# Setup block and attention block of an attention-and-experts kernel joined into one, with their work interleaved

## The chip, the core and the metric

The kernel runs on one core of a Trainium2 chip. That core has a matrix engine (TensorE, PE in the rows; PEld is its weight load), VectorE (DVE), ScalarE (ACT), GpSimd (POOL) and a queue engine (SyncE, SP) that issues most DMAs. Each engine runs its own list of instructions in order; they meet at semaphores. The metric is device time in microseconds, the median of several runs. The trace is one execution taken by the hardware profiler, with times in us from the first instruction.

## The reference, cut to what matters

```python
xn = ln(x, g_norm)                                   # x: 4 x 1024 x 512
q  = l2norm((xn @ Wq) as 16 heads of 64) * q_scale
kv = xn @ Wkv                                        # one K and one V head, 64 wide each
k  = l2norm(concat(null_k, k)) * k_scale             # null k, v come from cond_64
v  = concat(null_v, v)
pos = arange(-n + 1, n)[:, None]                     # the position network
h = silu(ln(pos @ w0 + b0, g0))
h = silu(ln(h @ w1 + b1, g1))
bias = (h @ w2 + b2)[i - j + n - 1]                  # one row of bias for each head
attn = softmax(q @ k * 8 + bias, causal and masked)  # + null column with its own bias
x1 = x + ln((attn @ v) @ Wout, g_out)
out = experts(x1)          # router logits from x1 and cond_64; top 2 of 8 experts, shared expert
```

All data are float32. Products that feed the softmax or the router are made from a high and a low part of each operand (three matmuls for one), so each weight matrix is split into a rounded part (`...h`) and the rest (`...l`).

## The kernel before

The program has three blocks with a barrier of all engines between them: `setup`, `attention`, `experts`. Only the first two are touched.

`setup` (from line 148) runs the position network on 1024 positions as 8 chunks of 128 rows (`h`, lines 352 to 391). Layer 1: VectorE makes `h` (L354) and its statistics (L368 to L373), ScalarE the first guess of the inverse root (L252, L254), VectorE refines it (lines 46 to 49) and applies mean and gain (L377), ScalarE applies Silu (L258), TensorE transposes `h` (L287), VectorE and ScalarE copy the halves out (L389, L264). Then the product with `w1` (L298), chunk by chunk, whose bias add and statistics VectorE does (L361, L365) with other small work beside them in `side(c)`. The second norm goes as the first, then the product with `w2` (L308). Beside this, ScalarE splits Wout and Wq (`Woh` L250, `Wqh` L268), GpSimd multiplies Wq by the null key (`wprod` L224) and makes `Wol` (L227), VectorE scales Wq and Wkv by the norm's gain (L341), sums `wprod` to the null columns (L394), and makes `Wql` (L403) and `Wkvl`. The split Wq goes back to DRAM (`wq_parts`), the exponentials of the bias rows too (`bias_rows`). The block ends when SyncE has seen all of these writes land.

`attention` starts with batch 0's rows of x (`xtok`, two loads of 1 MB): statistics (L1163), normalisation (L1180), transposes of 8 tiles of 128 rows (`T`, L943), split into `xnTh` (L723) and `xnTl` (L1186), then K and V of all 8 tiles in three groups (`kv`, L951; 36, 36 and 24 matmuls of 144 columns), Q for the first head pair (`Q`, L899), K transposed (`kT`), and from there the windows: for each of 4 batches, 4 groups of 2 head pairs, 10 steps each, of scores (L853), exp (L660), weighting by the bias exponentials `EB` (L1094) and values (L876). Tables (`PE_Q`, `ACT_Q`, `DVE_D`, ...) name the side work that stands beside each step: projections of the next head pairs, normalisation, and the next batch's K and V. `EB` has two buffers, filled by SyncE from `bias_rows`, one head pair each.

The order on each engine is the order in which the code is written; nothing is reordered. The lines that set the end of the setup are

```python
sp.wait_ge(s_bex, 48)
sp.wait_ge(s_wqd, 128)      # all writes of the setup have landed; then the block's barrier
...
x_load(0, 1)                # attention: first instruction of SyncE
x_load(0, 0)
```

Of the kernel before, what the change touches and what calls it, by code (L numbers as in the profile page):

```python
# [5 lines left out]
P = 128  # L6
F32 = mybir.dt.float32
# [8 lines left out]
H, DH = 16, 64  # L16
# [35 lines left out]
def arena(nc, sb):  # L52
# [17 lines left out]
    place("Woh", [P, 8, D], F32R)  # L70
    place("Wol", [P, 8, D], F32R)
# [18 lines left out]
    free = at[0]  # L90
    place("xnTh", [P, KD, S], F32R)
    place("xnTl", [P, KD, S], F32R)
    place("AO", [P, 8, S])
# [9 lines left out]
    place("V3", [P, NT, 3 * DH])  # L103
# [3 lines left out]
    place("rs0", [P, S])  # L107
    place("den", [P, S])

    at[0] = free  # L110
    for n in ("w0", "b0", "g0", "b1", "g1"):
        place("row_" + n, [P, D])
    place("gn", [P, KD])
    place("w1", [P, KD, D])
    place("w2", [P, KD, H])
    place("h", [P, NT, D])
    place("hT", [P, KD, S])
    place("W", [P, KD, KVC + KVW])
    place("Wqh", [P, KD, KVC], F32R)
    place("Wql", [P, KD, KVC], F32R)  # L120
    place("wo", [P, 8, D])
    place("wprod", [P, H, DH], offset=w)
    place("cond", [P, B * DH])
    place("wg", [P, NE, DH])
    place("wgp", [P, NE, DH])
    place("brow", [H, P + S])
    place("braw", [H, S])
    place("pos", [P, NT])
    place("flip", [P, P], offset=q)
    place("vh", [P, DH], F32R, offset=q + 512)  # L130
    place("vl", [P, DH], offset=q + 768)
    place("selt", [P, DH], offset=q + 1024)
    place("sel1", [P, 4], offset=q + 1280)
    place("st", [P, NT, 6])
    place("mv", [P, NT, 2])
    for n in ("ve", "y0", "nt", "rs"):
        place("s_" + n, [P, NT])
    for n in ("qs", "ks", "c2", "kn"):
        place("s_" + n, [P, DH])
    place("ss", [P, 4])  # L140
    place("maskf", [P, NTT])
    place("hcol", [H, 8])
    sb["mask8"] = nc.alloc_sbuf_tensor_at("mask8", [P, NTT], mybir.dt.uint8, offset=at[0])

def setup(nc, a, sb, dr, sem):

    with ExitStack() as ctx:
        def psum(name, shape):
            return ctx.enter_context(nc.psum_tensor(name, shape, F32))  # L150

        rows = {n: sb["row_" + n] for n in ("w0", "b0", "g0", "b1", "g1")}
        gn, w1, w2, h, hT, W, Wqh, Wql, wo, wprod, cond, wg, wgp, brow, braw, pos, st, mv, ss, maskf, mask8, hcol = (
            sb[n] for n in ("gn", "w1", "w2", "h", "hT", "W", "Wqh", "Wql", "wo", "wprod", "cond", "wg", "wgp", "brow",
                            "braw", "pos", "st", "mv", "ss", "maskf", "mask8", "hcol"))
        ve, y0, nt, rs, qs, ks, c2, kn = (sb["s_" + n] for n in ("ve", "y0", "nt", "rs", "qs", "ks", "c2", "kn"))
        pA = [psum(f"pA{i}", [P, 512]) for i in range(4)]
        pB = psum("pB", [H, 2, 512])
        pM = psum("pM", [P, NTT])

        s_rows, s_w, s_cond, s_x = sem("s_rows"), sem("s_w"), sem("s_cond"), sem("s_x")
        s_id, s_dve, s_var, s_y0 = sem("s_id"), sem("s_dvec"), sem("s_svar"), sem("s_sy0")
        s_z, s_silu, s_tr, s_ev, s_mm, s_mv = (sem("s_" + n) for n in ("z", "silu", "tr", "ev", "mm", "mmev"))
        s_b, s_bex, s_bx, s_kn = sem("s_b"), sem("s_bex"), sem("s_bx"), sem("s_kn")
        s_pw, s_dve2, s_hb = sem("s_pw"), sem("s_dve2"), sem("s_hb")
        s_kl, s_rs = sem("s_kl"), sem("s_rs")
        s_woh, s_wol, s_wqh, s_wql, s_wqd = sem("s_woh"), sem("s_wol"), sem("s_wqh"), sem("s_wql"), sem("s_wqd")
        s_kvw, s_kvh, s_mf, s_mr = sem("s_kvw"), sem("s_kvh"), sem("s_mf"), sem("s_mr")
        block = ctx.enter_context(nc.Block())

        def bcast(ap, n):

            return bass.AP(ap.tensor, ap.offset, [[0, P], [1, n]])

        @block.sync
        def _(sp):
            for n in ("w0", "b0"):
                sp.dma_start(rows[n][:], bcast(a[n], D)).then_inc(s_rows, 16)
            for n in ("g0", "b1", "g1"):
                sp.dma_start(rows[n][:], bcast(a[n], D)).then_inc(s_cond, 16)  # L180
            sp.dma_start(cond[:], bcast(a["cond"], B * DH)).then_inc(s_cond, 16)
            sp.dma_start(qs[:], bcast(a["q_scale"], DH)).then_inc(s_cond, 16)
            sp.dma_start(ks[:], bcast(a["k_scale"], DH)).then_inc(s_cond, 16)
            sp.dma_start(wg[:], bass.AP(a["wg"].tensor, 0, [[0, P], [DH, NE], [1, DH]])).then_inc(s_cond, 16)
            sp.dma_start(gn[:], a["g_norm"].rearrange("(k p) -> p k", p=P),
                         allow_slow_non_contiguous=True).then_inc(s_w, 16)
            sp.dma_start(W[:, :, 0:KVC], a["Wq"].rearrange("(k p) n -> p k n", p=P)).then_inc(s_w, 16)
            sp.dma_start(W[:, :, KVC:KVC + 2 * DH], a["Wkv"].rearrange("(k p) n -> p k n", p=P)).then_inc(s_w, 16)
# [1790 lines left out]
```

## Time and profile before

| | us |
|---|---|
| median of 3 runs (2314.01 to 2321.48) | 2315.57 |
| the profiled execution, device time | 2309.07 |
| its span, first to last instruction | 2307.3 |
| TensorE busy in the span | 2109.2 (91%) |
| VectorE busy | 1350.7 (59%) |
| ScalarE busy | 903.0 (39%) |
| GpSimd busy | 173.5 (8%) |

The profiled execution is 6.5 us below the median of the timed runs. The mean granted TensorE clock is 0.964 of full speed (2.4 GHz). In 40 slices of 58 us, TensorE's busy tenths are 3457 and then nines nearly throughout, with a 6 where attention ends and the experts begin: the low slices at the start are the setup and batch 0's preparation.
### The profile page before, as it was taken

Reading aid. Unit: us, or ns where it says so; the run is one execution under the profiler, and the core shown is the slowest. Engines: PE = TensorE matmul, PEld = TensorE weight load, DVE = VectorE, ACT = ScalarE, POOL = GpSimd, SP = SyncE. Lnnn points to the kernel's source line nnn. Section 1 sums busy time; section 2 is a strip of 40 time slices with the busy share of each in tenths; the row PEclk is TensorE's granted clock in tenths of the full one; section 3 lists DMA queues with packets and bytes.
Section 4 is the critical chain, followed back from the end, with each engine's and each line's share of the span. In section 5 each row is a group of like instructions: output and inputs, shape, how many; then the busy total and the mean of one; then the engine's idle time right before and its main releaser. Section 6 shows DMA issues by size and latency. Waiting matters only on the chain. (4 is left out here: it accounts for less than half of the span.)

```text
span 2307.3 us, 30885 instructions
## 1 busy us (share of the span) xinstructions
PE 2109.2 (91%) x10478; PEld 1448.5 (63%) x10479; DVE 1350.7 (59%) x2685; ACT 903.0 (39%) x1478; POOL 173.5 (8%) x205
## 2 busy tenths in 40 slices
PE   3457999999999999999999999966999999999998
PEld 1246666687666687666687666655875444444786
DVE  4735677776778776778776776665332222222466
ACT  2214555544655534565534555421112222222211
POOL 0300000000000000000000000014430000000354
PEclk9758999999999999999999999988999999999999
DMA  5124110125111025111024101035862222222576
GB/s 132 49 80 155 56 55 19 55 74 158 53 56 48 27 83 164 38 55 55 25 86 156 56 19 37 26 139 188 288 222 85 91 91 91 91 91 91 178 228 196
DMA packets 139071, 224.14 MB, mean 97 GB/s; under 512 B 19136, under 2 KB 68928, under 8 KB 136912
## 3 DMA queue, kind: packets, MB, share of 16 engines
q1 hardware_dynamic: 122256, 185.65, 24.8%
q0 software_dynamic: 10240, 33.56, 4.5%
q10 hardware_dynamic: 6464, 3.46, 0.6%
q8 instruction: 69, 1.13, 0.2%
q14 instruction: 42, 0.34, 0.0%
HBM read 142.87 MB, written 79.77 MB: 96 GB/s over the span
## 5 line engine op out<-in xcount | busy, mean ns | idle before, releaser
L876 PE MATMUL psV<-E,V 128*128 128x512 f32 (+3 forms) x1536 | 554.3, 494 | 0.0
L1094 DVE TENSOR_TENSOR E<-E,EB 128x1024 f32<-128x1024 f32 (+3 forms) x384 | 355.1, 955 | 113.0 <-ACT E L660 110.7
L660 ACT ACTIVATE E<-psS,negc 128x1024 f32<-128x1024 f32 (+1 forms) x320 | 323.5, 1022 | 196.9 <-PE psS L853 195.2
L876 PEld LDWEIGHTS psV<-E,V 128*128 128x128 f32 x1536 | 264.7, 190 | 181.3 <-issue 133.1
L1864 DVE TENSOR_TENSOR m_lh<-m_G,m_lh 128x256 f32<-128x256 f32 (+1 forms) x104 | 52.7, 507 | 357.8 <-ACT m_lh L1659 357.8
L1740 PE MATMUL m_G<-m_wgu,m_late 128*128 x576 | 259.1, 592 | 0.0
L853 PE MATMUL psS<-QT,KT 64*128 64x512 f32 (+3 forms) x2304 | 254.9, 358 | 0.9 <-ACT E L660 0.9
L853 PEld LDWEIGHTS psS<-QT,KT 64*128 64x128 f32 x2304 | 185.2, 186 | 63.6 <-issue 30.8
L1659 ACT ACTIVATE m_lh<-m_G 128x256 f32<-128x256 f32 (+1 forms) x104 | 46.7, 449 | 392.7 <-PE m_G L1740 216.5
L899 PE MATMUL psQ<-Wst,xnTh 128*128 128x256 f32 x896 | 186.9, 307 | 6.0 <-issue 5.2
L1740 PEld LDWEIGHTS m_G<-m_wgu,m_late 128*128 128x128 f32 x576 | 103.9, 190 | 103.3 <-issue 103.3
L899 PEld LDWEIGHTS psQ<-Wst,xnTh 128*128 128x128 f32 x896 | 143.4, 192 | 30.6 <-issue 27.1
L1769 PE MATMUL m_Y<-m_wd,m_late 128*128 x288 | 135.5, 593 | 0.0
L899 PE MATMUL psQ<-Wst,xnTl 128*128 128x256 f32 x448 | 126.8, 283 | 0.0
L1102 DVE COPY AO<-psV 64x512 f32<-64x512 f32 x128 | 88.1, 688 | 57.5 <-PE psV L876 56.2
L1580 POOL MEMSET credit<- 128x1 f32 x9 | 0.4, 98 | 1432.9 <-POOLq L563 1432.9
L872 PE MATMUL psV<-eT,sel 128*128 128x512 f32 x128 | 78.7, 614 | 11.7 <-DVE AO L1102 8.2
L899 PEld LDWEIGHTS psQ<-Wst,xnTl 128*128 128x128 f32 x448 | 85.9, 192 | 0.0
L988 PE MATMUL psS<-Woh,AOh 128*128 128x512 f32 x192 | 77.5, 404 | 1.4 <-DVE AOl L1230 1.4
L1124 DVE TENSOR_REDUCE small<-qn 128x8 f32<-128x512 f32 x64 | 43.7, 683 | 59.8 <-ACT qn L684 59.8
L1885 DVE COPY m_late<-m_H 128x256 f32<-128x256 f32 x72 | 30.6, 425 | 78.7 <-PE m_H L1753 78.7
L988 PE MATMUL psS<-Woh,AOl 128*128 128x512 f32 x192 | 75.8, 395 | 0.0
(310 smaller groups left out, 3457.8 us busy)
## 6 DMA issues: line engine op xcount, KB each, us to landing
EB<-bias_rows SPq DMA_DIRECT2D x32, 1024.0 KB, 5.6
sorted_rows<-zero SPq DMA_DIRECT2D x4, 4608.0 KB, 22.6
m_xq<-sorted_rows SPq DMA_DIRECT2D x72, 256.0 KB, 2.7
expert_rows<-m_yo SPq DMA_DIRECT2D x72, 256.0 KB, 2.0
Wst<-wq_parts SPq DMA_DIRECT2D x16, 1024.0 KB, 7.7
xtok<-in_x SPq DMA_DIRECT2D x8, 1024.0 KB, 8.6
xt<-in_x SPq DMA_DIRECT2D x32, 256.0 KB, 2.8
x_rows<-y SPq DMA_DIRECT2D x32, 256.0 KB, 2.0
```

Of the source, the lines that this page charges most:

```text
L660: act.activation(E[:, F % 4, :, 0:w], psS[F % 2][:, :, 0:w], ACT.Exp, bias=sb["negc"][:]).then_inc(e["exp_made"], 1)
L853: ins = pe.matmul(psS[F % 2][:, h, at:at + w], KT[rows, ks, j * P:(j + 1) * P], QT[rows, n % 2, qs, q:q + w], start=(s == 0), stop=(s == 2))
L872: pe.matmul(psV[:, h], sel[:, n % 2 * 2 + h], eT[:, 512 * c:512 * (c + 1)], start=True, stop=False, skip_group_check=True)
L876: ins = pe.matmul(psV[:, h, q - 512 * c:q - 512 * c + w], V3[:, j, DH * (1 - h):DH * (3 - h)], E[:, F % 4, h, at:at + w], start=False, sto ...
L899: ins = pe.matmul(q_bank(X)[:, 256 * i:256 * (i + 1)], xn_hl[x][:, k, t * P:(t + 1) * P], Wst[buf][:, w, k], start=(k + s == 0), stop=(k = ...
L988: ins = pe.matmul(y_bank(t), (AOh, AOl)[x][:, t % 2, g], (sb["Woh"], sb["Wol"])[w][:, g], start=(g + s == 0), stop=(g == 7 and s == 2))
L1094: ins = dve.tensor_tensor(E[:, F % 4, :, at:at + w], E[:, F % 4, :, at:at + w], EB[n % 2][:, :, q - P * j:q - P * j + w], ALU.mult)
L1102: ins = dve.tensor_copy(AO[rows, n % 8, 512 * c:512 * (c + 1)], psV[rows, h])
L1659: act.activation(lh[:, r % 2, 0:n], psG[r % 2][:, 0:n], ACT.Copy, scale=0.01).then_inc(e["t_made"], 1)
L1740: ins = pe.matmul(psG[u][:], xT[:, u, k, :], wgu[:, bass.ds(x, 1), k, :].rearrange("p a n -> p (a n)"), start=(k == 0), stop=(k == KD - 1))
L1769: ins = pe.matmul(psY[:], hT[:, u, k, :], wd[:, bass.ds(x, 1), k, :].rearrange("p a n -> p (a n)"), start=(k == 0), stop=(k == kh - 1))
L1864: dve.tensor_tensor(lh[:, u, 0:n], psG[u][:, 0:n], lh[:, u, 0:n], ALU.max).then_inc(e["l_made"], 1)
```

## The change

`setup` is gone as a function and as a block. Its instructions stand in the `attention` block, in the lists of each engine, between those of batch 0's preparation; the barrier between the two, SyncE's waits for all writes and one ScalarE table load go with it. In detail:

- Buffers: the setup's tiles lie over attention tiles that are not yet in use (`h` on `Woh`; `hT` and later `wo` on `Wol`; `W` and `Wql` on `AO`; `w1` on the second `EB` buffer). Waits guard each reuse.
- Loads: SyncE issues `w0`, `b0`, `g0`, half of x, Wq, the other half of x, and then the small loads with the mask nearly last. ScalarE issues 4 loads (w1, w2 and two columns) where it issued 10. Wout, g_out and the router's weight `wt` are loaded by SyncE after the network's last product, ahead of the second `EB` load.
- GpSimd makes only constants. VectorE multiplies `wprod` and makes `Wol`. The gain is no longer multiplied into W beforehand: the copies that split it take it as a scale.
- TensorE begins with the mask's flip, which waits for the mask on VectorE; batch 0's transposes `T` and its first K/V group stand between the network's steps.
- The group logits `glog` move into the first window, the split of Wout (4 pieces on ScalarE, 4 on VectorE) into the second group of head pairs.

TensorE's list before, from its first product to batch 0's first transposes (`pA`, `pM`, `pB` are the network's accumulators, `psQ` and `psT` those of attention):

```order
L287 MATMUL pA<-ident,h 128x128 x32
L298 MATMUL pA<-w_95,hT 128x512 x32
L304 MATMUL pM<-maskf,flip 128x32
L287 MATMUL pA<-ident,h 128x128 x32
L308 MATMUL pB<-hT,w_96 16x512 x8
L148 UNCONDITIONAL_BRANCH
L836 UNCONDITIONAL_BRANCH
L943 MATMUL psQ<-ident,xtok_70 128x128 x4
```

The block's end (L148) stood between the network's last product and the first transpose of x.

The same place of TensorE's list now (`psS` holds the network's accumulators, L729 is its transpose, L738 its product with w1, L857 is `T`, L867 is `kv`):

```order
L718 MATMUL psQ<-maskf,flip 128x32
L729 MATMUL psS<-ident,h 128x128 x32
L738 MATMUL psS<-w_101,hT 128x512 x32
L857 MATMUL psQ<-ident,xtok_70 128x128 x4
L857 MATMUL psT<-ident,xtok_70 128x128 x4
L729 MATMUL psS<-ident,h 128x128 x16
L857 MATMUL psQ<-ident,xtok_70 128x128 x4
L857 MATMUL psT<-ident,xtok_70 128x128 x4
L729 MATMUL psS<-ident,h 128x128 x16
L867 MATMUL psQ<-Wkvh,xnTh 128x144
```

The mask's flip is first, four tiles of x are transposed around the second norm, and the first K/V group follows the network's transposes directly; the product with w2 comes after it.

VectorE's list before, in the loop over the 8 chunks of the product with w1, from the third statistics to the sixth add:

```order
L365 BN_STATS st<-h 128x6
L361 TENSOR_TENSOR h<-pA,row_b_92 128x512
L341 TENSOR_SCALAR W<-W,gn 128x1152
L365 BN_STATS st<-h 128x6
L361 TENSOR_TENSOR h<-pA,row_b_92 128x512
L341 TENSOR_SCALAR W<-W,gn 128x1152
L346 TENSOR_TENSOR wgp<-wg,cond 128x512
L348 TENSOR_REDUCE glog<-wgp 128x8
L365 BN_STATS st<-h 128x6
L361 TENSOR_TENSOR h<-pA,row_b_92 128x512
```

Here the gain and the group logits stood beside add and statistics.

The same place now, in the loop's later chunks (L1359 is the add, L1378 the statistics, L1223 normalises x, L1090 makes `Wql`):

```order
L1359 TENSOR_TENSOR h<-psS,row_b_97 128x512
L1078 TENSOR_TENSOR wprod<-W,s_kn 128x1024
L1080 TENSOR_REDUCE W<-wprod 128x16
L1223 TENSOR_SCALAR xtok_70<-xtok_70,small 128x512 x4
L1378 BN_STATS st<-h 128x6
L1359 TENSOR_TENSOR h<-psS,row_b_97 128x512
L1090 SCALAR_TENSOR_TENSOR Wql<-W,gn,Wqh 128x1024 x2
L1378 BN_STATS st<-h 128x6
L1359 TENSOR_TENSOR h<-psS,row_b_97 128x512
L1090 SCALAR_TENSOR_TENSOR Wql<-W,gn,Wqh 128x1024 x2
L1378 BN_STATS st<-h 128x6
```

The null columns (chunks 2 to 5), four normalisations of x (chunk 5) and the whole of `Wql` (chunks 6 and 7) stand in the loop.

The core of the diff:

```diff
@@ SyncE
+            for n in ("w0", "b0"):
+                sp.dma_start(rows[n][:], bcast(a[n], D)).then_inc(s_rows, 16)
+            sp.dma_start(rows["g0"][:], bcast(a["g0"], D)).then_inc(s_gain, 16)
             x_load(0, 1)
+            sp.dma_start(W[:, :, 0:KVC], a["Wq"].rearrange("(k p) n -> p k n", p=P)).then_inc(s_W, 16)
             x_load(0, 0)
+            sp.dma_start(cond[:], bcast(a["cond"], B * DH)).then_inc(s_cond, 16)
...
+            sp.dma_start(mask8[:], a["mask"].rearrange("b (t p) -> p (b t)", p=P),
+                         allow_slow_non_contiguous=True).then_inc(s_mask, 16)
...
+            sp.wait_ge(s_wqd, 128)
             w_load(0, 0)
+            sp.wait_ge(s_bx, 2)
+            sp.dma_start(dr["bias"], brow[:]).then_inc(s_bex, 16)
...
             eb_load(0)
+            sp.dma_start(sb["enull"][:], bcast(dr["enull"], H)).then_inc(s_bex, 16)
             w_load(0, 1)
+            sp.wait_ge(s_mm, NT + 2)
+            sp.dma_start(wo[:], a["Wout"].rearrange("(k p) n -> p k n", p=P)).then_inc(s_wo, 16)
+            sp.dma_start(sb["gout"][:], bcast(a["g_out"], D)).then_inc(s_late, 16)
+            for k in range(KD):
+                sp.dma_start(sb["wtT"][:, k, :], bass.AP(a["wt"].tensor, k * P, [[1, P], [D, NE]]),
+                             allow_slow_non_contiguous=True).then_inc(s_late, 16)
@@ ScalarE
-            for i in range(2):
-                xy(0, i)
-            for o in range(8):
+            layer_root(0)
+            act.preload_act_table_set("silu_and_others")
+            silu(0)
+            for i in range(1, 8, 2):
+                hT_copy(0, i)
+            act.preload_act_table_set("natural_log_exp_and_others")
+            head_root()
+            xy(0, 0)
+            for k in range(KD):
+                wq_high(k)
+            for k in range(KD):
+                wkv_high(k)
+            xy(0, 1)
+            for o in range(2):
+                xh(0, o)
+            layer_root(1)
+            act.preload_act_table_set("silu_and_others")
+            silu(1)
...
+            bias_exp()
+            for o in range(6, 8):
                 xh(0, o)
@@ TensorE
+            turn_mask()
+            for i in range(8):
+                layer_T(0, i)
...
+            layer_1()
+            for o in range(2):
                 T(0, o)
-                if o == 3:
-                    kv(0, 0)
+            for i in range(4):
+                layer_T(1, i)
+            for o in range(2, 4):
+                T(0, o)
+            for i in range(4, 8):
+                layer_T(1, i)
+            kv(0, 0)
+            T(0, 4)
...
+            layer_2()
+            for o in range(5, 8):
+                T(0, o)
             for i in range(1, 3):
                 kv(0, i)
@@ VectorE
+            def null_columns(k):
+                dve.wait_ge(s_W, 32)
+                ch.link(dve.tensor_tensor(wprod[:], W[:, k, 0:KVC].rearrange("p (h d) -> p h d", h=H),
+                                          kn_[:].unsqueeze(1).to_broadcast([P, H, DH]), ALU.mult))
+                dve.tensor_reduce(W[:, k, KVC + 2 * DH:], wprod[:], AX.X, ALU.add).then_inc(s_pw, 1)
+                dve.wait_ge(s_pw, k + 1)
...
+            layer_gain(0)
+            head_scale()
+            for v in range(4):
+                xs(0, v)
+            xv(0, 0)
+            mask_float()
...
+            for c in range(NT):
+                dve.wait_ge(s_mm, c + 1)
+                dve.tensor_tensor(h[:, c, :], pA[c % 4], rows["b1"][:], ALU.add).then_inc(s_hb, 1)
...
+                if 2 <= c < 6:
+                    null_columns(c - 2)
+                if c == 5:
+                    for v in range(4):
+                        xn(0, v)
+                if c == 6:
+                    for k in range(2):
+                        wq_low(k)
+                if c == 7:
+                    for k in range(2, KD):
+                        wq_low(k)
+                dve.wait_ge(s_hb, c + 1)
+                ins = dve.bn_stats(mst[:, c, :], h[:, c, :])
+            ch.link(ins)
+            layer_gain(1)
+            for k in range(KD):
+                wkv_low(k)
+            for o in range(2):
                 xl(0, o)
-                if o == 3:
-                    kvc(0, 0)
+            for i in range(0, 4, 2):
+                hT_copy(1, i)
+            for o in range(2, 4):
+                xl(0, o)
+            for i in range(4, 8, 2):
+                hT_copy(1, i)
+            xr(0, 1)
+            for v in range(4, 8):
+                xn(0, v)
+            kvc(0, 0)
+            for o in range(4, 6):
+                xl(0, o)
+            bias_rows()
+            for o in range(6, 8):
+                xl(0, o)
+            null_selectors()
@@ tables of the windows
+ACT_WO = {(1, "end"): (("wo", 0),), (3, "end"): (("wo", 1),), (7, "end"): (("wo", 2),), (9, "mid"): (("wo", 3),)}
+DVE_WO = {(2, "pre"): (("wo", 0),), (4, "mid"): (("wo", 1),), (8, "mid"): (("wo", 2),), (9, "end"): (("wo", 3),)}
+DVE_GL = {(0, "pre"): (("glog", 0),), (0, "end"): (("glog", 1),), (1, "pre"): (("glog", 2),), (1, "mid"): (("glog", 3),)}
```

## Rows read from the trace of the kernel before

**Rows 1.** Stretches: PE, PEld, DVE, ACT, POOL busy us; granted clock; DMA share; GB/s.

```profile
0.00:37.39 37.39, 0.00 (x1) 0.05 (x2) 17.15 (x38) 5.69 (x9) 2.21 (x11) 1.00 0.81 203
37.39:71.72 34.33, 32.87 (x96) 16.97 (x96) 21.65 (x42) 9.77 (x12) 2.67 (x1) 1.00 0.00 1
71.72:124.50 52.78, 13.14 (x50) 7.22 (x50) 33.29 (x58) 15.96 (x24) 15.85 (x5) 0.66 0.25 81
124.50:159.80 35.30, 15.87 (x69) 13.72 (x69) 16.97 (x42) 6.43 (x13) 0.00 (x0) 0.50 0.26 90
159.80:172.66 12.86, 12.86 (x61) 12.86 (x61) 1.30 (x2) 0.23 (x1) 0.00 (x0) 0.50 0.00 0
172.66:209.96 37.30, 25.45 (x147) 22.33 (x146) 17.84 (x50) 11.12 (x26) 0.00 (x0) 0.73 0.49 161
```

**Rows 2.** Timeline to 44 us: start, us, engine, line, op, tiles, [idle before].

```profile
8.71 21.94 ACTq L238 DMA_DIRECT2D wtT<-in_L_cond_wt  x4
32.53 0.17 DVE L46 TENSOR_TENSOR s_nt<-s_y 128x8 f32<-128x8 f32 x1 [10.15 <-ACT s_y L254]
33.22 4.06 DVE L377 SCALAR_TENSOR_TENSOR h<-h,mv,row_g 128x512 f32<-128x512 f32 x6
34.68 5.02 ACT L258 ACTIVATE h<-h,s_rs 128x512 f32<-128x512 f32 x8
43.21 27.73 PE L298 MATMUL pA<-w,hT 128*128 128x512 f32 x64 [0.69 <-ACT hT L264]
```

**Rows 3.** VectorE to 210 us: line, shapes, count, busy us, mean ns, idle before.

```profile
L361 DVE TENSOR_TENSOR h<-pA,row_b 128x512 f32<-128x512 f32 x8 | 5.5, 692 | 9.5 <-PE pA L298 9.5
L394 DVE TENSOR_REDUCE W<-wprod 128x16 f32<-128x1024 f32 x4 | 4.9, 1220 | 7.4 <-POOL wprod L224 7.4
L403 DVE TENSOR_TENSOR Wql<-W,Wqh 128x1024 fp32r<-128x1024 f32 x4 | 4.6, 1204 | 0.0
L1180 DVE TENSOR_SCALAR xtok<-xtok,small 128x512 f32<-128x512 f32 x8 | 3.8, 542 | 0.1
```

**Rows 4.** Timeline of the network's second norm and last product, 73 to 94 us.

```profile
73.07 0.69 DVE L365 BATCH_NORM_STATS2 st<-h 128x6 f32<-128x512 f32 x1
76.73 1.28 ACT L258 ACT_TABLE_LOAD   x1 [1.60 <-DVE s_rs L49]
80.64 5.70 PE L287 MATMUL pA<-ident,h 128*128 128x128 f32 x32 [8.51 <-ACT h L258]
87.02 7.04 PE L308 MATMUL pB<-hT,w 128*16 128x512 f32 x16 [0.69 <-ACT hT L264]
```

**Rows 5.** Timeline of what followed the network, up to the first x rows.

```profile
98.81 8.81 POOL L227 TENSOR_TENSOR Wol<-wo,Woh 128x4096 fp32r<-128x4096 f32 x1
100.02 1.26 DVE L397 TENSOR_SCALAR braw<-pB,hcol 16x1024 f32<-16x1024 f32 x1
102.56 5.08 DVE L399 TENSOR_TENSOR hcol<-hcol 16x1 f32<-16x1 f32 x1
107.84 1.15 ACT L270 ACTIVATE brow<-braw,hcol 16x1024 f32<-16x1024 f32 x1 [15.79 <-DVE hcol L400]
130.24 2.88 DVE L1163 BATCH_NORM_STATS2 small<-xtok 128x6 f32<-128x512 f32 x4 [13.72 <-DMA xtok<-in_x]
```

**Rows 6.** TensorE timeline: K/V products of batch 0, then of batch 1.

```profile
159.78 0.49 PE L951 MATMUL psT<-Wkvh,xnTh 128*128 128x144 f32 x1 [0.39 <-DVE xnTl L1186]
...
454.13 0.27 PE L951 MATMUL psT<-Wkvl,xnTh 128*128 128x144 f32 x1
457.92 0.28 PE L951 MATMUL psT<-Wkvh,xnTl 128*128 128x144 f32 x1
```

**Rows 7.** Timeline of ScalarE: the first exp and the eleventh.

```profile
209.96 2.70 ACT L660 ACTIVATE E<-psS,negc 128x1024 f32<-128x1024 f32 x3
240.81 2.10 ACT L660 ACTIVATE E<-psS,negc 128x1024 f32<-128x1024 f32 x2
```

**Rows 8.** DMA issue: count, KB each, us from issue to landing.

```profile
mask<-in_mask_BxS_bf SPq DMA_DIRECT2D x1, 4.0 KB, 18.9
```

More of the change, by code:

```diff
@@ L106, in arena @@
     place("x1T", [P, 2, KD, P], offset=x + 12288)
[L107 to L122, printed above, removed]
@@ new lines, in arena, with packed @@
+    place("Wqh", [P, KD, KVC], F32R, offset=x)
+    place("w1", [P, KD, D], offset=e1)
+    place("wprod", [P, H, DH], offset=v3)
+    place("flip", [P, P], offset=q)
+    place("braw", [H, S], offset=d)
+    def packed(base, end, items):
+        for name, shape, *dt in items:
+            place(name, shape, *dt, offset=base)
+            size = 4
+            for n in shape[1:]:
+                size *= n
+            base += -(-size // 32) * 32
+        assert base <= end
+    packed(r, r + 4096, (("row_g1", [P, D]), ("cond", [P, B * DH]), ("vh", [P, DH], F32R), ("vl", [P, DH]), ("selt", [P, DH]),
+                         ("sel1", [P, 4])))
@@ L1004, in lg @@
             def lg(b, t):
+                if b == 0 and t == 0:
+                    pe.wait_ge(s_late, 80)
                 pe.wait_ge(e["x1T_copied"], 8 * b + t + 1)
@@ L1085, in _, with layer_gain @@
             ch = Chain(dve, cD)
+            def layer_gain(layer):
+                for c in range(NT):
+                    ins = dve.bn_aggr(mmv[:, c, :], mst[:, c, :])
+                ch.link(ins)
+                dve.tensor_scalar(mve[:], mmv[:, :, 1], LN_EPS, None, ALU.add).then_inc(s_var, 1)
+                gain = rows["g1" if layer else "g0"]
+                dve.wait_ge(s_g1 if layer else s_gain, 16)
+                for c in range(NT):
+                    dve.scalar_tensor_tensor(out=h[:, c, :], in0=h[:, c, :], scalar=mmv[:, c, 0:1], in1=gain[:],
+                                             op0=ALU.subtract, op1=ALU.mult).then_inc(s_z, 1)
+                    if c == 1:
+                        dve.wait_ge(s_var, layer + 1)
+                        dve.wait_ge(s_y0, 2 * layer + 2)
+                        newton(dve, ch, mrs[:], my0[:], mve[:], mnt[:], 1.0).then_inc(s_rs, 1)
@@ new lines, in wkv_low, with wq_low @@
+            def wkv_low(k):
+                dve.wait_ge(s_kvh, k + 1)
+                dve.scalar_tensor_tensor(out=sb["Wkvl"][:, k], in0=W[:, k, KVC:], scalar=gn[:, k:k + 1],
+                                         in1=hl(sb["Wkvh"][:, k]), op0=ALU.mult, op1=ALU.subtract).then_inc(s_kvl, 1)
+            def wq_low(k):
+                dve.wait_ge(s_wqh, k + 1)
+                dve.scalar_tensor_tensor(out=Wql[:, k, 0:KVC], in0=W[:, k, 0:KVC], scalar=gn[:, k:k + 1],
+                                         in1=hl(Wqh[:, k]), op0=ALU.mult, op1=ALU.subtract).then_inc(s_wql, 1)
@@ new lines, in _ @@
+            dve.wait_ge(s_rows, 32)
+            for c in range(NT):
+                ins = dve.scalar_tensor_tensor(out=h[:, c, :], in0=rows["w0"][:], scalar=pos[:, c:c + 1],
+                                               in1=rows["b0"][:], op0=ALU.mult, op1=ALU.add)
+            ch.link(ins)
+            for c in range(NT):
+                ins = dve.bn_stats(mst[:, c, :], h[:, c, :])
+            ch.link(ins)
+            layer_gain(0)
+            head_scale()
+            for v in range(4):
+                xs(0, v)
```

541 lines of the change are left out of this document (255 added, 286 removed).

## The prediction

> **What bounds the kernel now.** I read the page's 40 slices first: TensorE is at nine tenths or more from the fourth slice to the end, so only the first three slices, some 210 us, leave room. Then the stretches of these 210 us [rows 1]. The first exp of the windows starts at 209.96 [rows 7]; up to it TensorE is busy 100.2 of 210 us (the sum of its six stretches), and from 124.5 to 172.7 its granted clock is 0.50. No engine is full; what ends there is a chain over all of them. It has four parts: the network's first norm without any matmul, to 37.39; the product with w1, 27.73 us at full clock, beside which VectorE idles 9.5 us waiting for products [rows 2, 3]; from 71.72 to 124.50 the second norm, the product with w2, the weights' splitting and their way to DRAM; from 124.50 batch 0's x, of which no byte is asked for earlier, so VectorE idles 13.72 us for it [rows 5], and TensorE starts K and V in earnest at 159.78 [rows 6]. From there 12.9 us of K/V products and 37.3 us of Q, K transposed and the null column lead to the first exp. The change touches the chain up to 159.8. So I follow the new chain to the same K/V product (the group of tiles 0 to 2) and take the difference.
>
> **First norm.** Same loads first (w0, b0), so VectorE starts as before and is through the variance and the first two z at 22.38. ScalarE was then still issuing: the four wtT loads held it from 8.71 to 30.65, and VectorE waited 10.15 us for the root, until 32.53 [rows 2]. Now ScalarE issues four loads and has its table; the wait goes. VectorE's last z falls from 37.28 to 27.1. The Silu table, loaded on the path before (1.28 us, the kind in [rows 4]), is loaded while VectorE refines the root: Silu ends at 39.70 - 10.15 - 1.3 = 28.3.
>
> The Trainium skill (DMA: Bandwidth & Descriptors, Issuing engines are not separate DMA queues) says that starting DMAs from several engines saves only the starter's time, "usually small relative to the DMA itself". Here it was 21.94 us on ScalarE, ahead of its first instruction. By that rule freeing ScalarE would bring next to nothing, and the sum below would be 42 instead of 52.
>
> **The mask at the head of TensorE's list.** TensorE may not transpose before the mask's flip, and VectorE makes the mask only after the null key's scale (6 small instructions, about 1.2 us), four x statistics (2.88 [rows 5]), their aggregate (0.6) and a cast (0.2): 27.1 + 4.9 = 32.0. Its DMA is the last but one of SyncE's 15. Before it took 18.9 us to land [rows 8], and the queue now has x ahead, but no Wout or wtT beside it. Estimated to be issued between 12 and 16 us, it lands at 31 to 35. I take 33, a wait of 1 us; bounds 0 and 3. Behind it stand VectorE's `hT` copies and all of TensorE. Flip and 32 transposes: the second set took 5.70 [rows 4], and there is no more Silu to wait for; with the flip and the last copy I take 5.8. The product with w1 starts at 38.8 instead of 43.21.
>
> **The loop over 8 chunks.** TensorE gives a chunk each 27.73 / 8 = 3.47 us, the third at 49.2. VectorE's cost of chunks 2 to 7: six adds and statistics, 12 x 0.69 = 8.3 [rows 3]; four null columns, each a 1024-wide product and a 1024-wide sum, 4 x (1.20 + 1.22 + 0.1) = 10.1, priced by `Wql` and L394 [rows 3]; four x normalisations, 2.0; four `Wql`, 4.8 (they now have a scalar too; bounds 4.6 and 6.0). Sum 25.2, so the loop ends at 74.4, bound by VectorE, not TensorE (38.8 + 27.7 = 66.5). Before it ended at 73.76 [rows 4]. The whole lead is eaten here, but the loop now contains what came later: `wprod`, the sums, `Wql` and half of x. GpSimd's `Wol`, 8.81 us, beside which a 16-element VectorE instruction took 5.08 [rows 5], leaves the chain.
>
> **Second norm.** As before, less the Silu table load of 1.28 [rows 4]: transposes began 80.64 - 73.76 = 6.9 after the loop, now 5.6: 80.0. TensorE has idled 13 us, so it runs at half clock, as it did after the 8.51 us of idle before 80.64; I give the first sixteen transposes 3.4 of the 5.70. `T` 2 and 3 need VectorE's `xl` 0 and 1 (0.69 each), which follow its last z, some 7 us after the loop (81.5), and four small `Wkvl` (1.0): 83.9; two copies of `hT` to 85.3; the other four transposes, at full clock, to 87.5. K/V group one: 36 products, 0.108 us apart at full clock and 0.211 at half (neighbours in [rows 6]; 12.86 us for 60 in [rows 1]). I take full clock, since TensorE has worked without a longer break from 80.0: 3.9 us, to 91.4. `T` 4, then w2's product as before, 7.04 [rows 4]: 99.0.
>
> **To the K/V group of tiles 0 to 2.** It needs `xl` 6, which VectorE does after the bias rows, and before that ScalarE does the bias exp. `T` 5 0.5, `xh` 0.6, `xl` 0.7: 100.8. Bias rows 2.54 (100.02 to 102.56) and 0.3 without the stall [rows 5]: 103.6; exps 1.15 [rows 5] and 0.3: 105.1; `xh` 6 and `xl` 6: 106.5. TensorE starts that group at 106.6 instead of 159.78: 53.2 us earlier. It has idled 5 us, so I leave its 60 products at half clock, as before. After that come the same 37.3 us. Everything that this tail needs is there: the split Wq, done at 74, has 20 us to reach DRAM and come back; the bias rows leave at 105 and are wanted by `EB` some 17 us after the K/V products, near 137.
>
> The Trainium skill (TensorE: Matmul & The Clock Gate, What's actually happening) says that the throttled state is the default and sustained activity releases it. By it these products would not have run 12.86 us at 0.50 with TensorE busy all the time, as they did [rows 1]. Where the rule held, the sum would be 6 us larger; I follow the row.
>
> **What is added in the windows.** `glog` 0 stands before the first weighting, which came right after its exp: 1.4 us of VectorE, of which the projection on TensorE hides part; I take 1, bounds 0 and 2.8 (two of them). The other `glog`, four Wout copies on ScalarE and four subtractions on VectorE (4.8, as `Wql` [rows 3]) lie in slices where TensorE has nine tenths and VectorE six to eight: they cost 0 beside the matmuls, and if that cover were gone, at most the VectorE time of one group between two weightings, 2. Nothing is lost later: the experts block is the same.
>
> Sum: 53.2 - 1 = 52.2, say 52. Against the profiled execution, 2309.1 (span 2307.3 and 1.8 around it), that is 2257. The median shown is 6.5 above that execution; 2315.6 - 52 = 2263 is the forecast.
>
> **Rivals.**
> - *The clock stays up through K and V.* The idle of 5 us before the second group is short enough. For: the same products of batch 1 at 0.108 us. Against: at 0.50 before, for all of 12.86 us. Saves 60 x 0.103 = 6 more: 2257.
> - *The clock is still at 0.50 at the first K/V group.* For: these products did not raise it before. Then 3.7 on the group, 1.7 on the transposes before it, 2 on the start of w2's product are lost: 2270.
> - *Inputs or ScalarE's issue come late.* The x rows and Wq, 4 MB, stand before the mask, gains and `cond`; or ScalarE's four issues are held as the ten were. Everything up to the loop shifts one for one, at most the 10.15 won there: 2273.
> - *In-order lists lock each other.* VectorE now serves both jobs; each `xl` waits for ScalarE, which waits for TensorE, behind the other job's step. Some 12 such handovers lie between 74 and 107; at 2 us each the gain halves: 2288. Against: the one such wait in [rows 6] is 0.39 us.
> - *Slower.* SyncE puts Wout (2 MB), g_out and wtT before the second `EB` load; wtT held ScalarE 21.94 us. Wanted at the eleventh exp, 240.81 - 52 = 189; SyncE comes to these loads after K's transposes, near 139; with 22 for wtT the `EB` load still lands near 170. It costs nothing up to 19 us of further delay, and makes the kernel slower only beyond 71, when the second head pair would wait more than 52: 2325. Little speaks for it.
>
> **How the numbers follow.** Forecast 0.46 (its own range 2258 to 2271: +2 and -6 from the bounds of mask, `Wql` and windows, the rest for handovers); warm clock 0.15; cold first group 0.17; late inputs 0.11; locked lists 0.07; slower 0.03; 0.01 for no change, should the gain be given back inside the windows. A difference of 0.3%, 7 us, is about what a measurement of this kernel can tell from none. Faster by more: 0.96; within: 0.01; slower by more: 0.03. The range goes from 2250 (warm clock, and a median that lies, as the profiled execution does, some 6 lower) to 2280 (late inputs and the upper bounds) and leaves out the slower cases and half of the locked lists.
>
> **What would show it.** ScalarE's Ln of the network at 21 us, not 32. TensorE's first transpose near 33; if later, the row before names the mask or `cond`. The loop's last statistics near 74 with VectorE without idle from chunk 2 on. The K/V group of tiles 0 to 2 at 107, its pitch 0.211, its granted clock 0.50. First exp near 158. From there to the end the trace as before, to a few us. If the first exp comes at 158 and the end doesn't follow by 52, the windows gave it back, and the waits of TensorE for `E` or `AO` would have grown.

## The result, and the profile after

The changed kernel takes 2258.22 us (median of 4 runs, 2256.14 to 2259.1) against 2314.79 for the kernel before beside it: a ratio of 0.975, with a 95% interval of 0.9728 to 0.9772. The forecast was 2263, its range 2250 to 2280. The profiled execution took 2258.9, of a span of 2257.2 us; the span before was 2307.3, so the profiles differ by 50.1 us where the working had 52.

The new chain, by stretches of the changed kernel (busy us and instructions of each engine, then TensorE's granted clock, DMA share, GB/s):

```profile
0.00:31.65 31.65, 0.00 (x0) 0.01 (x2) 22.53 (x54) 7.99 (x12) 3.33 (x12) 1.00 0.76 231
31.65:65.57 33.92, 33.23 (x98) 17.64 (x99) 26.85 (x48) 10.49 (x19) 0.00 (x0) 1.00 0.19 62
65.57:103.91 38.34, 21.06 (x118) 14.73 (x116) 27.60 (x58) 15.90 (x26) 0.00 (x0) 0.77 0.26 84
103.91:116.75 12.84, 12.84 (x60) 12.84 (x61) 4.11 (x17) 0.00 (x0) 0.00 (x0) 0.50 0.02 2
116.75:153.77 37.02, 25.17 (x147) 22.04 (x146) 17.83 (x50) 11.13 (x26) 0.00 (x0) 0.73 0.43 127
```

VectorE is busy for 98.9 of the 153.77 us up to the first exp, where it was for 108.2 of 209.96 [rows 1, 7]. The 12.84 us at clock 0.50 are the K/V products of tiles 0 to 2 and 3 and 7; they are as long as before, only earlier. In the order of time (start, us, engine, line, what), the changed kernel's steps that the prediction named:

```profile
20.89 0.21 ACT L452 ACTIVATE s_nt<-s_ve 128x8 f32<-128x8 f32 x1 [15.46 <-DVE s_ve L1033]
31.42 0.17 DVE L1070 CAST maskf<-mask 128x32 f32<-128x32 uint8 x1
31.65 0.64 PE L718 MATMUL psQ<-maskf,flip 128*128 128x32 f32 x2 [31.65 <-DVE maskf L1070]
38.00 27.73 PE L738 MATMUL psS<-w,hT 128*128 128x512 f32 x64 [0.69 <-ACT hT L467]
71.83 0.69 DVE L1378 BATCH_NORM_STATS2 st<-h 128x6 f32<-128x512 f32 x1
89.43 7.04 PE L745 MATMUL psV<-hT,w 128*16 128x512 f32 x16
103.07 0.69 DVE L1229 TENSOR_TENSOR xnTl<-psT,xnTh 128x512 fp32r<-128x512 f32 x1 [1.88 <-ACT xnTh L571]
103.91 0.46 PE L867 MATMUL psT<-Wkvh,xnTh 128*128 128x144 f32 x1 [4.72 <-DVE xnTl L1229]
153.77 2.12 ACT L506 ACTIVATE E<-psS,negc 128x1024 f32<-128x1024 f32 x2
```

To be seen here: the Ln waits for VectorE and no longer for ScalarE's own issue (before it came after a wait of 10.15 on VectorE's side [rows 2]); TensorE waits 31.65 us for VectorE's cast of the mask; it stands still for 4.72 us ahead of the K/V group. That group comes 55.9 us earlier than before [rows 6] and the first exp 56.2 earlier. The end follows by 50.1 only, so 6.1 us were lost behind the first exp, where the prediction had put 1. The next stretches, of the changed kernel and then of the kernel before, hold the same work around the first exp of batch 1, 56 us apart:

```profile
485.00:496.00 11.00, 9.95 (x77) 8.48 (x76) 6.85 (x20) 4.61 (x9) 0.00 (x0) 1.00 0.14 51
496.00:499.50 3.50, 3.50 (x14) 3.00 (x14) 1.85 (x2) 1.03 (x1) 0.00 (x0) 0.51 0.85 215
```

```profile
541.00:552.00 11.00, 10.00 (x77) 8.55 (x76) 6.89 (x20) 4.67 (x9) 0.00 (x0) 1.00 0.19 62
552.00:555.50 3.50, 3.50 (x19) 2.41 (x19) 1.84 (x2) 1.01 (x1) 0.00 (x0) 1.00 0.85 224
```

TensorE did the same 77 matmuls in the 11 us ahead, with 1.05 and 1.00 us of idle; then one execution ran 3.5 us at 0.51 and the other at 1.00, 14 matmuls against 19. Such short stretches at half clock amid TensorE's dense work (without the pause between attention and experts and the last 12 us, where it has little to do) add up to 24 us behind the first exp in this profile of the changed kernel and to 10 us in that of the kernel before; at half speed the 14 us more cost 6 to 7, as an estimate. Exp by exp, the lead falls where such a stretch stands: it is 56.0 at the first exp of batch 1, 54.4 behind the stretch at 496 and 51.4 behind one of 6.8 us at 834; a stretch that the kernel before alone has, at 1228, gives 1.5 back. At the last exp it is 52.9. The group logits and the Wout splits cost 0.2: they stand ahead of the first exp of batch 1, the first weighting came 1.0 us late, and the seventeenth exp is 56.2 earlier again. TensorE's waits for `AO` and `E` in the windows are 8.2 and 0.9 us in both profiles; the sign that the prediction named for a loss there did not show.

### The profile page after: what moved, and what is told of

Its sections match the earlier page's. It is cut to its first block and busy times, and to the rows that moved or that the text cites. A ratio compares the mean times of both kernels' runs of the same rounds, so it can differ in the third digit from the quotient of the medians.

```text
span 2257.2 us, 30909 instructions
## 1 busy us (share of the span) xinstructions
PE 2107.2 (93%) x10478; PEld 1446.9 (64%) x10479; DVE 1351.0 (60%) x2691; ACT 903.0 (40%) x1483; POOL 155.5 (7%) x201
```

## The experiments

One figure serves for all: the start of the first exp, 153.77 in the changed kernel and 209.96 in the kernel before, since behind it the work is the same; the time follows it to within the few us of the next section. Times are medians; the kernel before was measured beside each on the same chip, at 2307.7 to 2309.8.

| run | first exp | us | ratio to the kernel before (95%) |
|---|---|---|---|
| again (changed kernel) | 154.60 | 2257.3 | 0.9768 (0.9740 to 0.9795) |
| before_moved | 199.81 | 2300.7 | 0.9965 (0.9956 to 0.9975) |
| late_issue | 156.22 | 2258.8 | 0.9785 (0.9762 to 0.9808) |
| late_full | 163.76 | 2264.0 | 0.9803 (0.9783 to 0.9824) |
| serial_x | 169.98 | 2268.8 | 0.9827 (0.9805 to 0.9850) |
| serial_late | 175.01 | 2276.1 | 0.9859 (0.9837 to 0.9882) |
| wql_later | 148.83 | 2248.9 | 0.9731 (0.9704 to 0.9759) |
| mask_later | 149.40 | 2251.5 | 0.9744 (0.9717 to 0.9772) |
| bias_later | 143.75 | 2244.1 | 0.9711 (0.9683 to 0.9738) |
| filler | 147.97 | 2248.1 | 0.9737 (0.9721 to 0.9754) |
| combo | 135.76 | 2240.4 | 0.9701 (0.9681 to 0.9722) |
| combo2 | 129.25 | 2230.2 | 0.9663 (0.9643 to 0.9684) |

### The 6 us behind the first exp

> The changed kernel once more, beside the same runs of the kernel before. Both traces so far agree up to the first exp (56.2 us earlier), but the profiled spans differ by 50.1. If the 6 us were given back by the change in the windows and the experts (by the Wout splits, the group logits or SyncE's later loads), the stretches at half clock after the first exp stand again at 496, 834 and 1670 and the times are again 2.3 to 2.7% under the kernel before. Rival: they come and go from one execution to the next, so other stretches are at half clock, and the ratio lies between 0.973 and 0.977 all the same.

Both were half right. Four of the five short stretches at half clock stood at the same places (497, 835, 1378, 1535), the fifth, at 1670, was gone, and the ratio is the same within its interval. Over the fourteen profiles of this study their sum lies between 10 and 24 us and the time from the first exp to the end between 2097 and 2104, long where the sum is large (24 us: 2103.4 and 2103.5; 10 us: 2097.3, 2098.4 and 2099.9). `bias_later` (below) settles it: its code in the windows is the changed kernel's, its stretches there add up to 6.8 us, as in the kernel before, and it needs 1266.2 us from the first exp to the last, the kernel before 1266.0; the changed kernel, with 13.7 us, needs 1269.3. From the last exp to the end, where nothing was changed, the changed kernel has 10.2 us of them and needs 834.1, the kernel before 3.4 and 831.3. So the loss is the clock's; why one placing of the program meets it and another doesn't stays open.

### ScalarE's issue: the part alone, and undone

The part alone, in the kernel before:

```diff
-                act.dma_start(sb["wtT"][:, k, :], ...)     # x4, on ScalarE ahead of its first Ln
+                sp.dma_start(sb["wtT"][:, k, :], ...)      # x4, behind SyncE's other loads
```

> The kernel before with one part of the change alone: its four wtT loads go from ScalarE's list to the end of SyncE's. The theory: VectorE's wait of 10.15 us for the root goes, and because the kernel before is one chain, all of it reaches the first exp: at 200 instead of 210, time 2305 instead of 2315. Rival: something else is late there (the mask, Wq, or wtT itself, for which ScalarE waits before it splits Wout), and half or more of it is lost: first exp 205 to 210, time 2310 to 2315.

The first exp comes at 199.81, 10.15 earlier: the whole of the wait that stood in [rows 2]. The time gains 7.1, not the 10 expected; behind the first exp this kernel has 17 us of short stretches at half clock. Undone in the changed kernel:

```diff
+            act.dma_start(sb["wtT"][:, k, :], ...)         # x4, behind the loads of w1, w2, b2, null_bias
             act.preload_act_table_set("natural_log_exp_and_others")
```

> The changed kernel with the four wtT loads back at the head of ScalarE's list, as the fifth to eighth of its loads. The theory (one chain, VectorE in order behind ScalarE's root): ScalarE is held until about 28 to 31 us, its Ln comes there instead of at 20.9, and everything up to the first exp shifts by 8 to 10: first exp at 162 to 164 instead of 153.8, time 2266 to 2268 instead of 2258. Rival (which engine starts a DMA matters little, as the Trainium skill has it in DMA: Bandwidth & Descriptors, Issuing engines are not separate DMA queues): Ln within 2 us of 20.9, first exp 153 to 156, time 2258 to 2260.

The theory missed, and the rival came close: Ln at 23.94, 3.05 late, the first exp 2.45 late, and a time that can't be told from the changed kernel's.

```profile
4.01 18.60 ACTq L445 DMA_DIRECT2D wtT<-in_L_cond_wt  x4
```

ScalarE has slack here: in the changed kernel it had idled 15.46 us ahead of its Ln. Of the 18.60 us, only what ends later than VectorE's variance (20.9), with the table load of 1.28 behind it, is paid for. What was missing were the loads ahead of the four. With Wout and g_out in front of them, as before:

```diff
+            act.dma_start(wo[:], ...)                      # and again later, where the changed kernel has it
+            act.dma_start(sb["gout"][:], ...)
+            act.dma_start(sb["wtT"][:, k, :], ...)         # x4
             act.preload_act_table_set("natural_log_exp_and_others")
```

> As late_issue, but with all six loads that the kernel before had on ScalarE ahead of its first norm: Wout (2 MB, loaded once more later, as the changed kernel does), g_out and the four wtT. In late_issue the wtT loads held ScalarE 18.6 us from 4.01, so the Ln came 3.0 us late and not 10. The theory as mended (a starter is held while the loads ahead of it drain, so the 2 MB of Wout count too): ScalarE is held until 28 to 31, Ln there, first exp at 161 to 165. Rival (the four slow wtT loads are all that holds it, Wout costs only its own issue of about 1 us): Ln at 24 to 25.5, first exp at 156 to 158.

ScalarE's issues in that kernel, and its first work:

```profile
3.73 0.82 ACTq L443 DMA_DIRECT2D wo<-in_L_cond_Wout  x1
4.59 4.09 ACTq L444 DMA_DIRECT2D gout<-in_L_cond_g_out  x1
8.71 21.07 ACTq L446 DMA_DIRECT2D wtT<-in_L_cond_wt  x4
31.10 0.21 ACT L453 ACTIVATE s_nt<-s_ve 128x8 f32<-128x8 f32 x1
```

The four wtT loads hold ScalarE for 21.07 us here and for 18.60 us without Wout and g_out ahead, and start 4.7 us later; VectorE waits 9.50 us and the first exp comes 9.99 late. The mended theory's numbers hold (Ln at 31.10 where it had 28 to 31), its mechanism only in part: of the 7.2 us by which the last issue ends later, 4.7 are the later start, most of it the issue of g_out (4.09), and 2.5 a longer hold. Whether Wout's 2 MB made either longer is not shown, since no run has it without g_out. What the rows do show is that an issue has no fixed price: in the changed kernel SyncE issues g_out in 0.86 us, at 136.25, and then the same four wtT loads in 13.15:

```profile
137.16 13.15 SPq L380 DMA_DIRECT2D wtT<-in_L_cond_wt  x4
```

Put back alone, wtT costs 2.45 of the 10.15; taken away alone, it gives back all of it. Both are true: only what goes beyond ScalarE's slack is paid for, and the loads ahead use part of the slack up.

### x: early loads and interleaving

```diff
 # VectorE; TensorE and ScalarE alike
-  xs, xv, xr, xn between the chunks; xl 0 to 5 between hT's copies; bias_rows(); xl 6, 7
+  hT's copies; bias_rows(); xs, xv, xr, xn, xl 0 to 3; kvc 0; xl 4 to 7
```

> The changed kernel with its early loads of x and without a barrier, but all steps of x (statistics, normalising, transposes, splits, K/V) after the bias rows, as the kernel before had them. The theory (the interleaving itself is worth about as much as the chain of x steps that it covers): bias rows end near 90 instead of 101, then the 29.5 us that x took before from its first statistics to the K/V group of tiles 0 to 2: that group at 119 instead of 103.9, first exp at 169 instead of 153.8, time 2273. Rival (interleaving only moves the same work about, since VectorE is the bound in both orders; the gain was in the early loads): first exp 154 to 157, time 2258 to 2261.

Measured 169.98, the K/V group at 120.26: the theory's numbers to 1.3 us (the time, 2268.8, is 4 below its 2273). VectorE went from the bias rows into x without a break, so the 16.2 us are what the interleaving covers.

```diff
-            x_load(0, 1)          # among SyncE's first loads
-            x_load(0, 0)
...
             sp.wait_ge(s_bx, 2)
+            x_load(0, 1)
+            x_load(0, 0)
```

> As serial_x, but the x loads are asked for only when the bias exps are done, as the end of the block did before. The theory: the x rows land 10 to 14 us after they are asked for, VectorE waits for them as it did (13.72 us), and the first exp comes at 179 to 183, time 2284 to 2288. Rival (the loads are hidden behind other steps, selectors and writes): first exp as in serial_x, within 3 us.

175.01 instead of 179 to 183: only 5.0 us more, and neither theory nor rival. VectorE's end of the bias rows, SyncE's loads of x and VectorE's first x statistics in this kernel:

```profile
89.28 0.14 DVE L1086 TENSOR_SCALAR hcol<-hcol 16x1 f32<-16x1 f32 x1
90.88 0.93 SPq L317 DMA_DIRECT2D xtok<-in_x  x2
96.40 2.88 DVE L1194 BATCH_NORM_STATS2 small<-xtok 128x6 f32<-128x512 f32 x4 [6.98 <-DMA xtok<-in_x]
```

Asked for at 90.88 with the DMA engines idle, the first x rows were there at 96.4. The 13.72 us of the kernel before [rows 5] were not a load's time, but mostly that nothing asked for it: its bias exps ended at 109.0 [rows 5] and x was there at 130.24, 21.2 us later, where it takes 5.5 here. The gain of 56.2 thus comes in four pieces, the first two read from `serial_late` against the kernel before, which differ in more than one thing, the last two from one edit each: 18.1 up to the bias exps (109.0 to 90.9, of which ScalarE's issue is 10 and the other 8 are not taken apart), 15.7 for the end of the block (21.2 to 5.5), 5.0 for the early loads, 16.2 for the interleaving; together 55.0; the last 1.1 lie between the first x statistics and the first exp.

### The waits that are left

> The changed kernel with the four Wql subtractions (4.94 us) taken out of the loop over the chunks and put into VectorE's later wait beside the product with w2. The theory (VectorE is what bounds the loop): its last statistics end at 67.6 instead of 72.5, everything behind it shifts by 4.9, first exp at 148.9, time 2253. Rival (the loop's end is set by TensorE's product and the handovers as well, or Wq comes late to its Q products now): less than 1.5 us of it reaches the first exp.

```diff
-                if c == 6: wq_low(0); wq_low(1)      # in VectorE's loop over the chunks
-                if c == 7: wq_low(2); wq_low(3)
...
             xl(0, 4)
+            for k in range(KD): wq_low(k)
             xl(0, 5)
```

First exp at 148.83: the 4.9 us came through in full, so VectorE bounds that loop, as the prediction had it. The loop itself ends at 68.62, 3.9 earlier, in a run that was 0.65 late at its sixth chunk.

> The changed kernel with the mask's flip behind TensorE's product with w1, and VectorE's copies of hT ahead of the null key's scale and the x statistics. The theory (TensorE waits at its head for VectorE's list, not for the mask's DMA, which had landed at 28.5): TensorE transposes from 25.6 instead of 32.1 and starts the product with w1 at 32 instead of 38.0; since the loop is bound by VectorE, only the idle time that VectorE had up to 48.6 (6.4 us) can be won, of which I expect 3 to 5: first exp at 149 to 151, time 2254. Rival (VectorE is full, so an earlier TensorE brings nothing): first exp at 153 or later.

```diff
-            turn_mask()                   # TensorE: first
             for i in range(8): layer_T(0, i)
             layer_1()
+            turn_mask()
 ...
-            head_scale(); xs, xv; mask_float()            # VectorE, ahead of hT_copy(0, i)
+            head_scale(); xs, xv; mask_float()            # behind two and four of the copies
 ...                                                       # xs 4 to 7 into chunk 0, mask_turned() into chunk 7
```

TensorE's first two groups of this kernel:

```profile
25.45 6.35 PE L729 MATMUL psS<-ident,h 128*128 128x128 f32 x32 [25.45 <-ACT h L460]
32.48 27.73 PE L738 MATMUL psS<-w,hT 128*128 128x512 f32 x64 [0.69 <-ACT hT L467]
```

TensorE's product is 5.5 us earlier and the first exp 4.4; VectorE's loop ends at 68.0. The head of TensorE's list did cost, and it was VectorE's 4.7 us of other work ahead of the cast (26.74 to 31.42 in the changed kernel), not the mask's landing (issued at 20.09, there 8.4 us later).

> The changed kernel with the bias rows behind the last two x splits on VectorE, and the bias exps behind the last two copies on ScalarE. The theory: TensorE no longer stands still for 4.7 us ahead of the K/V group of tiles 0 to 2, which starts at 99.3 instead of 103.9, and because it doesn't stand still its clock stays at 1.00: products 0.108 us apart instead of 0.213, 6 us less, first exp at 141 to 144, time 2247. Rival (these products run at half clock whatever TensorE did before, as the prediction took it): pitch 0.213, first exp at 149, time 2253.

```diff
-            bias_rows()                                   # VectorE; bias_exp and xh on ScalarE alike
             for o in range(6, 8): xl(0, o)
+            bias_rows()
```

The K/V group starts at 99.03 and takes 6.37 us. Its stretches in this kernel, ahead of the group and the group itself:

```profile
95.80:99.03 3.23, 2.16 (x15) 1.31 (x13) 1.29 (x2) 1.08 (x2) 0.00 (x0) 1.00 0.00 0
99.03:105.40 6.37, 6.37 (x58) 6.37 (x58) 5.33 (x16) 1.93 (x3) 0.00 (x0) 1.00 0.01 3
```

(58 of the 60 matmuls left a record.) The group starts 4.9 us earlier and is 6.5 us shorter, and 10.0 of the 11.4 reach the first exp, since the null key's selectors kept VectorE from the K/V copy. Whether the order or the clock did the second half, this tells by itself:

> The changed kernel in its own order, with 40 more transposes of the identity on TensorE (some 4.4 us, into PSUM that nobody reads) in the 4.7 us for which it stands still ahead of the K/V group of tiles 0 to 2. Theory (these products ran at half clock because TensorE had stood still): the group starts at 103.9 as before but its products follow 0.108 us apart at clock 1.00, the 4.5 us at half clock behind them get shorter too, first exp at 145 to 148 instead of 153.8, time 2250. Rival (bias_later won its 10 us by its order alone, and transposes don't keep the clock up): pitch 0.213, first exp at 153.5 to 155, time 2257.

```diff
             for o in range(5, 8): T(0, o)
+            for i in range(40): pe.transpose(psS..., ident[:], ident[:])
             for i in range(1, 3): kv(0, i)
```

The filler and the first K/V product behind it:

```profile
100.33 4.53 PE L985 MATMUL psS<-ident 128*128 128x128 f32 x40
105.22 0.31 PE L868 MATMUL psT<-Wkvh,xnTh 128*128 128x144 f32 x1 [0.36 <-DVE xnTl L1232]
105.36 0.27 PE L868 MATMUL psT<-Wkvl,xnTh 128*128 128x144 f32 x1
105.47 0.28 PE L868 MATMUL psT<-Wkvh,xnTl 128*128 128x144 f32 x1
```

The group came 1.3 us later than in the changed kernel (this run was 1.3 late already ahead of it), its products 0.11 us apart instead of 0.213, and the first exp at 147.97. Forty matmuls that compute nothing made the kernel 9.2 us faster than the changed kernel on the same chip (2248.1 against 2257.3 of `again`; 6.6 of it ahead of the first exp, the rest behind it, where this profile has 10 us of short stretches at half clock and that of `again` 17). So the half clock of that group was the price of the 4.72 us of standing still ahead of it.

### Versions that beat both

> The edits of wql_later, mask_later and bias_later together, and the null key's selectors behind the first Q normalisation (in bias_later they kept VectorE from the first K/V copy, which came 3 us late). Theory (the three waits lie one after the other on one chain, so they add up): 4.9 + 4.4 + 10.0 + 2 to 3 = 21 to 22 off the first exp's 153.8, less 1 to 2 for Wq, which then comes back from DRAM near 97: first exp at 132 to 135, time 2235 to 2238. Rival (they share one slack: with the mask out of the way TensorE's product, not VectorE, ends the loop): first exp at 137 to 140, time 2240 to 2243.

```diff
 # the edits of wql_later, mask_later, bias_later, and on VectorE
-            null_selectors()              # ahead of kvc(0, 1)
             ...
             qns(0)
+            null_selectors()
             vals(0)
```

135.76, 18.0 earlier than the changed kernel, between the theory's 132 to 135 and the rival's 137 to 140; the time, 2240.4, lies in the rival's range. The three waits add up to 19.3 alone, and 18.0 came through: TensorE now waits 2.30 us for the split Wq to come back, and 3.4 us of Q's products behind that wait run at half clock. The rival's cause is not there: VectorE has no idle time in the loop from chunk 2 on, which ends at 63.33.

> As combo, and the product with w2 (7.04 us), which only the bias rows need, stands behind the K/V products on TensorE, beside VectorE's K normalisation; the bias rows stand behind that. Theory: the K/V group of tiles 0 to 2 no longer waits for that product, TensorE works through at full clock, and another 5 to 7 us go: first exp at 126 to 130, time 2229 to 2233. Rival (the split Wq, back from DRAM near 100, and the bias rows, which TensorE needs out of the way before K's last transposes, become the wait): first exp at 131 to 136, no better than combo.

```diff
             T(0, 4)                       # TensorE
-            layer_2()
             for o in range(5, 8): T(0, o)
             for i in range(1, 3): kv(0, i)
-            Q(0, 0); Q(0, 1)
+            layer_2()
             for i in range(4): kT(0, i)
             Vf(0)
+            Q(0, 0); Q(0, 1)
 ...
-            bias_rows()                   # VectorE, ahead of xl 6
+            bias_rows()                   # behind kn(0)
```

129.25, and 2230.2 us, both where the theory had them: 24.5 us off the first exp and 27 off the time of the changed kernel (0.9663 of the kernel before beside it, against 0.9768). In its stretches the K/V group and then the product with w2 run at clock 1.00; the wait is now behind them:

```profile
83.12:89.90 6.78, 6.78 (x60) 6.74 (x60) 5.99 (x6) 0.10 (x1) 0.00 (x0) 1.00 0.04 14
89.90:97.00 7.10, 7.08 (x18) 1.47 (x16) 5.44 (x14) 1.05 (x3) 0.00 (x0) 1.00 0.84 285
97.00:104.20 7.20, 4.16 (x19) 3.67 (x19) 5.85 (x20) 2.62 (x5) 0.00 (x0) 0.74 0.44 146
```

From 97.0 TensorE stands still for 3.06 us until the bias rows are out of its PSUM, and pays with half clock again: the rival's second wait is there too, only smaller than the gain.

## Why the prediction was right, point by point

- **ScalarE's issue.** Right in place and size: Ln at 20.89 (21), the wait of 10.15 gone, shown by the part alone (10.15) and undone (9.99). Too simple was that wtT held ScalarE: with wtT alone it is 2.45. By the Trainium skill's rule (DMA: Bandwidth & Descriptors, Issuing engines are not separate DMA queues) the starter's time would have been small. These runs disagree: it was 21.94 us for four loads that landed 15.1 us after their issue (the median), and VectorE waited for 10.15 of them.
- **The mask at the head of TensorE's list.** VectorE's list was right (the cast ends at 31.59, said 32.0); the wait of 1 us behind it failed. The mask was issued at 20.09, not between 12 and 16, and landed 8.4 us later, not 18.9, so at 28.5 and not at 33, ahead of the cast. From the flip to the product it took 6.35 where 5.8 were taken. That the product started at 38.00 (38.8) is in part luck: the two errors cancel in part.
- **The loop over the chunks.** Right that VectorE bounds it, shown by wql_later; it ended at 72.52 (74.4). The sum for chunks 2 to 7 was 25.2 and is 23.9 in the trace (48.60 to 72.52): most neighbours on VectorE overlap by some 0.08 us (the add at 48.60 takes 0.69, the next product starts at 49.21), and the working added up durations, with gaps of 0.1 for the null columns.
- **Second norm to w2.** Transposes 5.6 us after the loop, as said (78.10); first K/V group at full clock, 4.04 us (3.9); the product with w2 ended at 96.47 (99.0), 1.9 of the difference being the loop's and the rest the steps between it and the first K/V group, which started at 84.83 (87.5).
- **The K/V group.** 103.91 (106.6), at 0.50 for 12.84 us as said. The term of the sum was 53.2 and measured 55.9. (The pitch at half clock is 0.213 in both kernels, not the prediction's 0.211; and its own terms put the first exp at 156.8, not near 158.) The rival of the warm clock was rightly not the forecast, and it was one edit away: filler and bias_later give the 6 us that it was priced at (6.4 and 6.5 in the group). The rule of the Trainium skill (TensorE: Matmul & The Clock Gate, What's actually happening) would have had the half clock released by these products. Here 12.84 us of them in a row did not do it, while in bias_later the same products kept a clock that was up at 1.00 for their 6.37 us.
- **The windows.** Said: 1 us, with bounds of 0 and 2.8, and nothing later. Measured: 0.2 up to batch 1, and then 6.1 us for stretches at half clock, which no step had. That is the mis-sized term. It took back more than the 3.0 us by which the first exp came earlier than the sum had it. That 50.1 stands so near 52 is luck to that extent: +3.0 and -5.1 cancel in part.
- **The median.** The forecast added the 6.5 us by which the profiled execution of the kernel before lay under its median. The changed kernel's lies 0.7 above its own, so 2263 became 2258. The 6.5 us were no property of the kernel before: its 36 later runs, in four groups, have medians of 2307.7 to 2309.8, and beside `again` the gain is 51.4 us where the result shows 56.6.
- **The range of the forecast.** Its bounds (mask 0 to 3, `Wql` 4.6 to 6.0, windows 0 to 2.8) add up to 2.2 more gain and 5.0 less, not 2 and 6.

## What to carry to other kernels

Price an idle gap of TensorE with what its clock costs behind it: here 4.72 us of waiting made the next 12.84 us twice as long, and matmuls without a purpose in the gap paid for themselves. When two jobs are interleaved on in-order engines, look for the step that only one of them needs (the bias rows, the mask, the Wq split) ahead of the step that both wait for, and move it back. A starter's list is priced by when its last entry is through against when its engine is first needed: 18.60 us of issuing that began at 4.01 cost 2.45, and 21.07 that began at 8.71 cost 9.99.

## What the runs showed of the hardware that was not expected

- Four loads of 4 KB held ScalarE for 18.60 us, and for 21.07 with Wout and g_out issued ahead of them; the same four held SyncE for 13.15 in the changed kernel.
- The same TensorE work with the same idle ahead (1.00 and 1.05 us) ran at 1.00 in one kernel and at 0.51 for 3.5 us in another.
- The two loads of x, 1 MB each, took 6.9 us from issue to landing with nothing else under way (median of the two, serial_late), and 14.8 among the first loads of the changed kernel.
